# A later layer's casts moved, first-pass gate/up chunks cast on their way into SBUF, and a tail and a layer-norm chain re-ordered

## The edit

- Layer 0's gate/up weights are no longer cast into the scratch tensor during attention. In pass 0 each chunk is loaded as int32 by one casting DMA on the GpSimd queue into its raw buffer, once its buffer's sums and matmuls are done and its first half is stored to the scratch tensor by the SyncE queue.
- Layer 0's down weights are requested in quarters during pass 0; attn1's weights are cast during pass 1, layer 1's gate/up weights during passes 2 and 3.
- The first pass's rows are loaded and transposed one attention tile earlier.
- Pass 3's down stage begins with its last tile; the tail's 64 rows, its first piece and its first weight come during that stage, its other weights between the chunks of pass 4. The rounds of the tail take 35 slots of pass 4 in place of 32, and on VectorE the tail's pieces stand before the chunk sums, which are made in two halves.
- The chain takes one step for each chunk in place of two, in another order on VectorE, ScalarE and GpSimd.

```diff
...
         def tail_slots(i):
 
-            if i < 14:
-                return (0, 0, 0, 0, 0, 1, 2, 4, 5, 7, 9, 11, 12, 13)[max(i, 0)]
-            if i < 46:
-                return 13 + 6 * ((i - 14) // 4) + (2, 3, 5, 6)[(i - 14) % 4]
-            return min(TAIL_SLOTS, 61 + 2 * (i - 45))
+            if i < 12:
+                return (1, 1, 1, 2, 3, 4, 5, 6, 7, 9, 10, 12, 13)[max(i, -1) + 1]
+            if i >= 46:
+                return 62 if i == 46 else TAIL_SLOTS
+            starts = [12 + 35 * k // 8 for k in range(9)]
+            k = max(q for q in range(8) if starts[q] <= i)
+            return 13 + 6 * k + (2, 3, 5, 6, 6)[i - starts[k]]
...
                         x_tile(n + 4)
-                    if n >= 29:
-                        x_tile(32 + 2 * (n - 29))
-                        x_tile(33 + 2 * (n - 29))
+                    if n >= 28:
+                        x_tile(32 + 2 * (n - 28))
+                        x_tile(33 + 2 * (n - 28))
...
                         if B < 7:
                             for q in X_AFTER.get(2 * j + dh, ()):
                                 x_tile(xf_unit(B + 1, q))
+                    if B + 1 == TAIL_PASS and j == 6:
+                        next(tail)
...
-            def chunk_sums(B, hc):
+            def chunk_sums(B, hc, half):
                 c = 24 * PLAIN[B] + hc
                 w, o = GR0(c), WOUT0(c)
+                if half:
...
+                    return
...
-                dv.tensor_tensor(out=A[:, o + 1536:o + 2048], in0=A[:, w + 512:w + 1024], in1=A[:, w + 1024:w + 1536],
-                                 op=ALU.add).then_inc(S["wsum"], 1)
-                dv.tensor_tensor(out=A[:, o + 2048:o + 2560], in0=A[:, w + 1536:w + 2048], in1=A[:, w:w + 512],
-                                 op=ALU.add).then_inc(S["wsum"], 1)
...
                     dv.scalar_tensor_tensor(out=A[:, H0 + hc * 1024 + half * 512: H0 + hc * 1024 + (half + 1) * 512],
                                             in0=bank(2 * (i % 3) + 1), scalar=DQ, in1=SG(i), op0=ALU.mult, op1=ALU.mult
                                             ).then_inc(S["pair_free"], 1)
-                    if half == 0:
-                        chunk_sums(B, hc)
                     tail_pieces(B, i)
+                    chunk_sums(B, hc, half)
...
+                settle()
+                if part == 0:
                     if k < len(chain):
-                        aggr(0)
-                        keys.append(("c", C_OF[chain[k]]))
+                        c = C_OF[chain[k]]
+                        dv.wait_ge(S["cx_in%d" % (k % 3)], 16 * C_NTH[c])
+                        bn(0, CX(c)[:, 0:512], CX(c)[:, 512:1024])
                     if k:
-                        aggr(1)
-                        keys.append(("d", C_OF[chain[k - 1]]))
-                    settle()
-                    if k < len(chain):
-                        variance(0, EPS_LN * EPS_LN, 1.0 + EPS_LN)
-                    if k:
-                        variance(1, EPS_LN)
-                    normal(keys, 0 if k < len(chain) else 1)
+                        d = C_OF[chain[k - 1]]
+                        dv.wait_ge(S["c_bet"], d + 1)
+                        bn(1, CW(d)[:, 0:512], CW(d)[:, 512:1024])
...
-                    chain_step(B, 2 * g)
...
-                    chain_step(B, 2 * g + 1)
+                    chain_step(B, g)
...
-                if k:
-                    d = C_OF[chain[k - 1]]
+                q = k - 2 if part == 0 else 6 if g == 23 else -1
+                if 0 <= q < len(chain):
+                    d = C_OF[chain[q]]
                     cnt, rs, nb = R[("d", d)]
                     ac.wait_ge(S["nb"], cnt)
                     ac.activation(out=CW(d), in_=CW(d), func=AF.Identity, scale=rs, bias=nb).then_inc(S["c_z"], 1)
...
-                    chain_step(B, 2 * g)
+                    chain_step(B, g)
+                    if g:
+                        gate_silu(B, g - 1)
                     ac.wait_ge(S["m3"], ch + 1)
                     if ch >= 2:
                         ac.wait_ge(S["h0"], ch - 1)
                     ac.activation(out=TB_(g), in_=bank(group_bank(g, "m3")), func=AF.Copy, scale=DQ).then_inc(S["k12"], 1)
                     ac.wait_ge(S["m4"], ch + 1)
                     ac.activation(out=TC_(g), in_=bank(group_bank(g, "m4")), func=AF.Silu, scale=DQ).then_inc(S["s21"], 1)
-                    if g:
-                        gate_silu(B, g - 1)
-                    chain_step(B, 2 * g + 1)
...
+                if B + 1 == TAIL_PASS:
+                    next(tail)
 
             def tail_program():
 
-                for i in range(4):
-                    ac.wait_ge(S["rx_st%d" % i], 16 * 8)
-                ac.wait_ge(S["radd"], 32)
...
                 yield
+                for i in range(4):
+                    ac.wait_ge(S["rx_st%d" % i], 16 * 8)
+                ac.wait_ge(S["radd"], 32)
...
+            def raw_chunk(c):
+                po.dma_start(out=A[:, GR0(c):GR0(c) + 2048], in_=gu[0][c * 128:(c + 1) * 128, :]
+                             ).then_inc(S["gc_in%d" % (c % 4)], 16)
...
                 for n in range(32):
-                    if n < 12:
-                        cast_raw(0, n)
-                    elif n < 17:
-                        po.dma_start(out=s_l1w[n - 12][:, :], in_=l1w[n - 12][:, :], max_dma_last_dim=4096
-                                     ).then_inc(S["cast_w"], 16)
-                    elif n < 29:
-                        cast_raw(1, n - 17)
...
+                    if n == 30:
+                        po.wait_ge(S["xst"], 36)
+                        raw_chunk(0)
+                        raw_chunk(1)
+
+            def layer1_casts(B, g):
+                if B == 1 and g % 4 == 3 and g < 20:
+                    po.dma_start(out=s_l1w[g // 4][:, :], in_=l1w[g // 4][:, :], max_dma_last_dim=4096
+                                 ).then_inc(S["cast_w"], 16)
+                if B in (2, 3) and g % 4 == 3:
+                    cast_raw(6 * (B - 2) + g // 4)
...
+                        po.wait_ge(S["up"], i + 1)
+                        if i // 2 + 4 < 24:
+                            po.wait_ge(S["wsum"], 4 * (i // 2 + 1))
+                            po.wait_ge(S["raw_st%d" % (i // 2 % 4)], 16 * (i // 8 + 1))
+                            raw_chunk(i // 2 + 4)
+                        if i % 12 == 9:
+                            down_weights(0, i // 12)
                     tail_pieces(B, i)
 
             def gate_up(B):
...
                         for dh in range(2):
-                            wait_fill(po, ("TP", 2, dh))
-                        down_weights(1)
+                            wait_fill(po, ("TP", 3, dh))
+                        down_weights(1, 0)
...
+                    if bt < 3:
+                        down_weights(1, bt + 1)
...
             po.wait_ge(S["pv"], 32)
-            po.wait_ge(S["xst"], 40)
-            down_weights(0)
+            raw_chunk(2)
+            raw_chunk(3)
...
+            def raw_store(c):
+                sp.wait_ge(S["gc_in%d" % (c % 4)], 16 * (c // 4 + 1))
+                sp.dma_start(out=s_gu[0][c * 128:(c + 1) * 128, 0:1024], in_=A[:, GR0(c):GR0(c) + 1024]
+                             ).then_inc(S["raw_st%d" % (c % 4)], 16)
...
                 for n in range(32):
                     if n + 9 < 32:
                         x_load(n + 9)
-                    if n == 27:
+                    if 24 <= n < 28:
+                        sp.wait_ge(S["xst"], n + 5)
+                        xf_load(n - 24)
+                    if n == 28:
                         for dc in (6, 7):
                             wait_fill(sp, ("G", 7, dc))
-                        for f in range(4):
+                        for f in range(4, 8):
...
-                    if n == 28:
-                        sp.wait_ge(S["xst"], 34)
-                        xf_load(4)
-                        xf_load(5)
-                    if n == 29:
-                        for dh in range(2):
-                            wait_fill(sp, ("V", 31, dh))
-                        sp.wait_ge(S["xst"], 36)
-                        xf_load(6)
-                        xf_load(7)
-                        sp.wait_ge(S["wraw0"], 16 * 24)
-                        for c in range(2):
-                            raw_chunk(c)
...
-                sp.wait_ge(S["down"], 64)
...
-                for w in range(4):
-                    sp.dma_start(out=A[:, LW0[w]:LW0[w] + 8192].rearrange("p (c d) -> p c d", d=1024),
-                                 in_=s_l1w[w].rearrange("(c p) d -> p c d", p=128)).then_inc(S["l1w_in%d" % w], 16)
+
+            def layer1_weight(w):
+                sp.dma_start(out=A[:, LW0[w]:LW0[w] + 8192].rearrange("p (c d) -> p c d", d=1024),
+                             in_=s_l1w[w].rearrange("(c p) d -> p c d", p=128)).then_inc(S["l1w_in%d" % w], 16)
...
             def gate_up_plain(B):
```

(155 more changed lines are left out.)

59 lines of the change are left out of this document (29 added, 30 removed).

## The computation

```python
# layer 0, x: (16, 2048, 1024) float32
x = x + LN(attn0(LN(x)))        # causal softmax attention, one head of 1024
x = x + LN(ffn(LN(x), w_gate0, w_up0, w_down0))
# layer 1
x = x + LN(attn1(LN(x)))        # 16 heads of 64 over the last 32 keys of K and Kp
x = x + LN(ffn(LN(x), w_gate1, w_up1, w_down1))

def ffn(x, w_gate, w_up, w_down):          # int32 weights, times 1/127
    h = silu(x @ w_gate.T / 127) * (x @ w_up.T / 127)     # 3072 hidden
    return h @ w_down.T / 127
```

## Where the time went without the edit

| | before |
|---|---|
| time, median of 2 runs | 2843.07 us (2842.62 to 2843.52) |
| the profiled execution: time, span of its slowest core | 2841.46 us, 2839.9 us |
| TensorE busy / weight loads | 2541.5 us (89%) / 1173.9 us (41%) |
| VectorE, ScalarE, GpSimd busy | 1464.6 us (52%), 860.3 us (30%), 1017.2 us (36%) |
| mean granted TensorE clock of that core | 0.965 |
| DMA queues: hardware, software | 386.84 MB, 40.6% of 16 engines; 54.53 MB, 15.4% |

### One profiled run, no edit

One profiled execution on the slowest core, in us unless ns is written; L12 is line 12 of the kernel. 1 busy time (PEld: TensorE's weight loads), 2 busy tenths in 40 slices (PEclk: granted clock), 3 DMA queues, 4 the chain that ended last, 5 costly groups with the idle time before them and its releaser, 6 DMA issues.

```text
span 2839.9 us, 40656 instructions; the slowest of 8 cores (2824.2 to 2839.9 us)
## 1 busy us (share of the span) xinstructions
PE 2541.5 (89%) x12704; PEld 1173.9 (41%) x12704; DVE 1464.6 (52%) x3409; ACT 860.3 (30%) x1230; POOL 1017.2 (36%) x684
## 2 busy tenths in 40 slices
PE   5889989967999999999999967777799999999998
PEld 2444444433444444444444423333344444344443
DVE  3144444342446666565666526443466566665443
ACT  2333333221112443243244203333124423431320
POOL 0021112110005674574577201110156755744432
PEclk9999999979999999999999988898899999999999
DMA  9299899968753563455356454721445444543431
GB/s 194 36 182 187 130 171 173 168 133 177 214 195 136 161 209 119 171 193 179 142 174 204 163 189 114 164 82 71 154 151 184 172 181 148 183 166 132 154 123 74
DMA packets 127506, 443.97 MB, mean 156 GB/s; under 512 B 11872, under 2 KB 13920, under 8 KB 127296
## 3 DMA queue, kind: packets, MB, share of 16 engines
q1 hardware_dynamic: 99648, 386.84, 40.6%
q0 software_dynamic: 27648, 54.53, 15.4%
HBM read 397.03 MB, written 134.48 MB: 187 GB/s over the span
## 4 chain that ended last, share of the span: by engine, by line
PE 68%; DVE 11%; issue 7%; DMA 6%; ACT 4%; SPq 1%; POOL 1%; DVEq 1%; ACTq 0%; another core or an unknown queue 0%; POOLq 0%
PE PS L564 21%; PE PS L482 21%; PE PS L517 9%; PE PS L425 3%; PE PS L368 3%; PE PS L380 3%; PE PS L401 3%; DMA s_gu<-A 2%; PE PS L358 1%; DMA A<-xa 1%; PE PS L446 1%; ACT A L1219 1%; DVE NB L807 1%; DVE BNS L755 1%; DVE NY L786 1%
## 5 line engine op out<-in xcount | busy, mean ns | idle before, releaser
L482 PE MATMUL PS<-A 128*128 128x512 bf16 x4032 | 884.3, 379 | 59.1 <-ACT A L1232 43.5
L564 PE MATMUL PS<-A 128*128 128x512 bf16 x3072 | 672.0, 380 | 0.0
L482 PEld LDWEIGHTS PS<-A 128*128 128x128 bf16 x4032 | 390.2, 98 | 551.2 <-issue 98.4
L564 PEld LDWEIGHTS PS<-A 128*128 128x128 bf16 x3072 | 299.9, 98 | 357.7 <-issue 3.3
L1449 POOL TENSOR_TENSOR A<-A 128x1024 f32<-128x1024 f32 x64 | 150.5, 2351 | 679.4 <-DVE A L1007 679.4
L517 PE MATMUL PS<-A 128*128 128x512 bf16 x1536 | 365.1, 399 | 17.7 <-DMA A<-s_gu 17.7
L1129 ACT ACTIVATE A<-PS 128x512 bf16<-128x512 f32 (+5 forms) x246 | 175.1, 727 | 350.8 <-PE PS L368 136.8
L1384 POOL TENSOR_TENSOR A<-A 128x1024 f32<-128x1024 f32 x32 | 75.2, 2349 | 543.1 <-ACT A L1171 543.1
L970 DVE SCALAR_TENSOR_TENSOR A<-PS,A 128x512 f32<-128x512 f32 x144 | 99.4, 690 | 283.7 <-ACT A L1232 193.0
L517 PEld LDWEIGHTS PS<-A 128*128 128x128 bf16 x1536 | 154.0, 102 | 214.0 <-issue 57.5
L1396 POOL TENSOR_TENSOR A<-A 128x512 bf16<-128x512 f32 x144 | 182.7, 1269 | 162.1 <-DVE A L926 162.1
(11 more groups left out here) (121 smaller groups left out, 2724.4 us busy)
## 6 DMA issues: line engine op xcount, KB each, us to landing
A<-s_gu SPq DMA_DIRECT2D x144, 896.0 KB, 5.5
A<-x_in SPq DMA_DIRECT2D x64, 512.0 KB, 18.5
A<-xa SPq DMA_DIRECT2D x64, 512.0 KB, 7.7
A<-xc SPq DMA_DIRECT2D x64, 512.0 KB, 7.4
s_gu<-A SPq DMA_DIRECT2D x48, 640.0 KB, 4.1
s_gu<-gu POOLq DMA_DIRECT2D x48, 512.0 KB, 52.5
A<-s_gu SPq DMA_DIRECT2D x96, 256.0 KB, 4.8
xa<-A SPq DMA_DIRECT2D x32, 512.0 KB, 13.5
```

What stands on the lines that cost most here:

```text
L482: ins = pe.matmul(b, A[:, w + cc * 128:w + (cc + 1) * 128], A[:, x + cc * 512:x + (cc + 1) * 512], start=(fresh and cc == 0), stop=(cc == ...
L564: ins = pe.matmul(b, A[:, H0 + hc * 1024 + j * 128: H0 + hc * 1024 + (j + 1) * 128], A[:, WD0 + hc * 1024 + dh * 512: WD0 + hc * 1024 + (d ...
```

## A guess before measuring

The prediction took TensorE to bound the kernel where it is fed, so it summed its waits: 36 + 20 + 24 + 20 less 10 and 10 is 80 us saved, giving 2763 us, between 2700 and 2822 us.

## Measured

The kernel now needs 1.4% less time.

The changed kernel takes 0.9863 of the time before (95% interval 0.9833 to 0.9893), about 39 us less; the median of its 11 runs is 2812.36 us (lowest 2791.69) against 2843.25 us. Some executions are disturbed on one half of the chip and take up to about 3200 us: the medians hold them, the ratios leave them out. The profiled execution took 2798.94 us (2841.46 before), with a span of 2797.4 us.

The account below looks back on a forecast made before the run.

Parts of the forecast that it names:

- the 10 us for these casts: Passes 1 to 3: the casts moved there delay factored weight chunks now and then, a loss of 10 us.
- The tail: Layer-1 tail, between pass 3 and pass 5: TensorE's waits shrink, 36 us at the start and 20 in the rounds.
- The start: Before the layer-1 tail's first transpose: fetching rows and first weight during pass 3's down product saves 36 us.
- the rounds: Tail's eight rounds: VectorE's tail pieces ahead of halved chunk sums save 20 of 63 us of TensorE waits.
- The chain: Factored passes: the new layer-norm chain order takes perhaps half of 43.5 us of waits for ScalarE's first copy, 24 us.
- The end of attention: End of attention: casts leave this stretch and the first pass's rows are fetched earlier, a gain of 20 us.
- pass 0: Pass 0: arriving casts of chunks and down weights make it bound by transfers, a loss of 10 us.
- The rival named: Pass 0's casts and stores do not overlap, later casts cost another 30 us: 2900 us; slower had chance 0.06.

## Review

### Why the prediction was wrong

The prediction was 2763 us, between 2700 and 2822, faster by over 2%; the kernel became 1.4% faster, about 39 us where 80 were forecast. The direction was right and the size half of the forecast, because three terms of the sum were mis-sized, one of them tenfold. That the time still lies inside the range is luck: two gains about twice as large as forecast made up for part of a loss ten times as large.

**The main cause: the casts moved into passes 1 to 3.** The step that failed is the 10 us for these casts: the prediction let them delay the factored passes' weight chunks "now and then", and put this down without adding up the time that they take of the DMA engines. They cost about 100 us: with nothing changed but these 17 casts (23 MB as written) put back into attention, the kernel took 2696.07 us, 0.9488 of the time before, and the gate/up stages of passes 1 to 3 went from 206.5, 169.2 and 166.3 us to 146.2, 147.3 and 148.1 us, while attention ended 3 us later. The page before had their price in engine time: the software queue moved 54.53 MB in 15.4% of a span of 2839.9 us, 437 us of all 16 engines or 8.0 us for each MB written. The 10.49 MB of attn1's weights so ask for 84 us in pass 1, and the trace after shows 84 us, beside 88 us of the pass's own transfers; that is 172 us for a stage that needs 146. A chunk then landed in 10.7 us in place of 6.5 with only two loaded ahead, and TensorE waited 68.2 us for chunks in passes 1 to 3. The other 31 us are busy time: TensorE took 463 us for the three stages on the core that was slowest, at granted clocks of 0.88, 0.94 and 0.97, against 432 us at 0.99 to 1.00 with the casts in attention. The Trainium skill, "DMA: Bandwidth & Descriptors", section "Queues, rings and completion order", says that each DMA engine takes turns between the queues that have work for it, a packet at a time; the trace is in line with this, as the hardware queue's loads slowed from 6.5 to 10.7 us without being shut out. In passes 2 and 3 the engines have room on average (shares of 0.71 and 0.74), but in pass 2 they are 0.93 busy while a cast is in flight, and a chunk load that overlaps one took 9.8 us in place of 6.3. With the casts cut into quarters 80 of the 100 us stayed (2782.51 us). In pass 1 that shows that the bytes weigh more than the size of a burst; in passes 2 and 3 it stays open how much of the 80 us is the bytes and how much GpSimd's time for issuing four times as many transfers.

**The tail was sized at 56 us and gave 100.** The start was counted rightly: 36.3 us of waiting went, though 7.3 us for one of the tail's later weights came in. In the rounds 20 of 63 us were counted and 44 went (38.9 and 24.3 to 7.5 and 11.8 us). And the clock was left out: TensorE's busy time in pass 4 fell from 245.6 to 222.3 us for the same work, as the granted clock rose from 0.86 to 0.99 once the engine idled less. Of the 100 us, 29 come from VectorE making the tail's maximum before the chunk sums, which it makes in two halves: with the sums made in one go ahead of the maximum again, pass 4 took 278.2 us in place of 249.2.

**The chain was sized at 24 us and gave 51.** The prediction let about half of the 43.5 us of waits for ScalarE's first copy go; all of them went. Passes 5 and 6 became 10.7 and 11.9 us shorter, and passes 1 to 3, with the casts out of them, 10.5, 8.4 and 9.2 us. No run undid the chain's new order alone; that the gain is its doing rests on these waits.

**The end of attention** (20 us forecast) gave 13 us, and **pass 0** lost 9 us where 10 were forecast. That number is right for another reason than the one given. The prediction priced the casts of pass 0 by the 26.3 us in which one matrix landed, 237 us in all, and had the pass bound by transfers. In its gate/up stage the 16.93 MB cast took 58.2% of 194.1 us, 113 us of all engines, and the DMA engines were 0.93 busy, but the stage became 1.2 us shorter. The loss is in the down stage, 10.6 us longer: on the slowest core TensorE waited 7.1 us there for down weights, whose last quarter is asked for late in the pass, and took 2.9 us more at a granted clock of 0.95. Attention's gain and pass 0's loss belong together, and together they bring nothing: with layer 0's chunks cast during attention again as well, the kernel took 2699.46 us against 2696.07.

Sum of the measured terms: 100 + 51 + 13 less 9 and 104 (100 in the gate/up stages of passes 1 to 3, 4 in their down stages) is 51 us by medians over the cores; the median span of the cores fell by 47 us in the profiled executions, and the time of the slowest core by about 39. The rival named, that casts and stores would not overlap in pass 0, did not happen there; its second half, later casts that eat the savings, did, at over three times the 30 us it was given.

### What to carry to other kernels

Before moving transfers from one stage to another, add up engine time for the stage that receives them: a queue's share times its span, divided by its MB, gives us per MB, and a stage whose own transfers plus the new ones exceed its length becomes longer by at least the difference. That is a lower bound: pass 1 became 60 us longer where the sum gives 26, and passes 2 and 3, where the sum stays below the length, still lost 22 and 18 us, because a cast fills the engines while it lasts and only two chunks are loaded ahead. A stage that looks crowded (attention at a DMA share of 0.85) can still be the cheaper place for bulk casts: 17 of them cost 3 us there, at a share of 0.69, though putting all back cost another 16 us. And where a two-input VectorE operation can meet a GpSimd operation, put it behind whatever another engine waits for.

### What the runs showed of the hardware

A two-input VectorE addition of 128x512 bf16 took 0.42 us alone and 2.12 us when it met GpSimd's 128x1024 product, of about 2.0 us each (two in 4.01 us). The Trainium skill, "SBUF — State Buffer", section "Who interferes with whom", says that a VectorE instruction with two SBUF inputs contends with a GpSimd instruction that reads SBUF, over a port pair that the two share under an exclusive lock. The trace agrees: each of the two additions lasts about one whole product.

Casting transfers took 6.7 to 8.5 us of all 16 engines for each MB written, by place: 8.5 us in attention of the kernel before (55.5% of 643.8 us for 41.95 MB), 8.0 us in pass 1 after (84 us for 10.49 MB), and 6.7 us in pass 0 after, where they go straight into SBUF (113 us for 16.93 MB). The plain transfers of pass 1 took 3.1 us for each MB before (84 us for 27.13 MB).
